# A four-layer graph network: the first two steps of the second attention pass placed between the encoder's last chunks

## The edit

Steps 0 and 1 of the second pass are issued on TensorE among the encoder's last turns: `encode_nodes(1)` now stands ahead of the last chunk's product, `combine(0)` ahead of `encode_nodes(2)` and `combine(1)` ahead of `encode_nodes(3)`. ScalarE keeps the first four turned blocks ahead of the encoder's chunks 6 and 7, makes the tanh of tile 3 directly behind chunk 7, and the tanh of tile 4 before the last blocks are kept; from then on it makes tiles in pairs (5, 6), (7, 8) and so on, and the last by itself, where it was (4, 5) to (30, 31). The order of the slots changes so that the slot in the buffer `xc` comes at step 5, the sixth, where it came at step 4; tiles 3 and 4 wait for steps 0 and 1 instead. The early temporaries of the ELU behind the pass lie in `att[:, 3]` instead of `f1[:, 1]`.

```diff
--- before.py
+++ after.py
@@ -149,7 +149,7 @@
         w_out = wbd_x[:, :, 0:P]
         enc_tmp = [[node_b[:, (NB - 4 + 2 * k) * F:(NB - 2 + 2 * k) * F] for k in range(2)],
                    [row_tmp[0], col_max[:, :, :].rearrange("p a b -> p (a b)")]]
-        early_e, early_r = [f1[:, 1, k * N // 2:(k + 1) * N // 2].rearrange("p (k n) -> p k n", k=2) for k in range(2)]
+        early_e, early_r = [att[:, 3, k * N // 2:(k + 1) * N // 2].rearrange("p (k n) -> p k n", k=2) for k in range(2)]
 
 
         adj_flat = adj_t[:, :, :].rearrange("p b i -> p (b i)")
@@ -241,7 +241,7 @@
 
         def tile_slot(u):
 
-            return u if u < 3 else (0, 3, 1, 2)[(u - 3) % 4]
+            return u if u < 3 else (0, 1, 3, 2)[(u - 3) % 4]
 
         def even_tile(u):
 
@@ -311,11 +311,11 @@
                 sp.wait_ge(spilled[k], 16 * SPILLS[k])
             sp.wait_ge(last_sums, 2)
             for u in range(STEPS):
-                if u == 4:
+                if u == 5:
                     sp.wait_ge(full["emb"], 8)
                     sp.wait_ge(var_ready, EMB_MEASURED)
                 elif u >= 3:
-                    sp.wait_ge(step_done, max(u - 3, 1))
+                    sp.wait_ge(step_done, u - 2 if u < 5 else u - 3)
                 sp.dma_start(odd_tile(u), odd_heads[u:u + 1].rearrange("o p n -> p (o n)")).then_inc(odd_in[u % 4], 16)
             sp.wait_ge(step_done, STEPS)
             sp.dma_start(x_now[:], x.rearrange("(b p) f -> p b f", p=P)).then_inc(in_res, 16)
@@ -422,11 +422,11 @@
                     act.wait_ge(spilled[2], 16 * SPILLS[2])
                 elif u == 2:
                     act.wait_ge(att_done, STEPS - 1)
-                elif u == 4:
+                elif u == 5:
                     act.wait_ge(full["emb"], 8)
                     act.wait_ge(var_ready, EMB_MEASURED)
                 else:
-                    act.wait_ge(step_done, max(u - 3, 1))
+                    act.wait_ge(step_done, u - 2 if u < 5 else u - 3)
                 act.activation(even_tile(u), f1[:, 2 * pair, :], ACT.Tanh, scale=0.5,
                                bias=f2_half[:, j, 2 * pair:2 * pair + 1]).then_inc(tanh_done, 1)
 
@@ -502,20 +502,23 @@
             act.wait_ge(enc_bias_ready, 1)
             for k in range(6):
                 encode_parts(k)
-            keep_emb((0,))
+            keep_emb((0, 1, 2, 3))
             encode_parts(6)
-            keep_emb((1,))
             encode_parts(7)
-            keep_emb((2, 3, 4, 5))
+            even_tanh(3)
+            keep_emb((4, 5))
+            even_exp(3)
+            even_tanh(4)
             act.wait_ge(elu_done, 8)
             keep_emb((6, 7))
-            even_tanh(3)
-            even_exp(3)
-            for u in range(4, STEPS, 2):
+            even_exp(4)
+            for u in range(5, STEPS - 1, 2):
                 even_tanh(u)
                 even_tanh(u + 1)
                 even_exp(u)
                 even_exp(u + 1)
+            even_tanh(STEPS - 1)
+            even_exp(STEPS - 1)
             act.wait_ge(out_bias_ready, 1)
             act.wait_ge(step_done, STEPS - 3)
             elu_parts("yw", lambda k: out_bias[:, 0:1], range(NC), early_tmp=True)
@@ -1369,14 +1372,15 @@
             for f in range(FB):
                 encode_half(6, f)
             encode_nodes(0)
+            encode_nodes(1)
             pe.wait_ge(enc_bias_ready, 1)
             for f in range(FB):
                 encode_half(7, f)
-            for i in range(1, NC - 1):
-                encode_nodes(i)
             combine(0)
-            encode_nodes(NC - 1)
-            for u in range(1, STEPS):
+            encode_nodes(2)
+            combine(1)
+            encode_nodes(3)
+            for u in range(2, STEPS):
                 if u == 6:
                     pe.wait_ge(out_scaled, FB)
                     pe.wait_ge(kept["emb"], 5)
```

## What the kernel has to compute

```python
Xh = X.reshape(n, H, D).transpose(1, 0, 2)
Xw = jnp.einsum('hnd,hde->hne', Xh, W)
f1 = jnp.einsum('hnd,hd->hn', Xw, V[:, 0, :, 0])
f2 = jnp.einsum('hnd,hd->hn', Xw, V[:, 1, :, 0])
sig = jax.nn.sigmoid(f1[:, :, None] + f2[:, None, :])
att = masked softmax of sig over the rows of adj
Xa = jnp.einsum('hij,hjd->hid', att, Xw)              # first pass
Xn = _batchnorm(Xc, enc_bn_gamma, enc_bn_beta)        # Xc is Xa, n x F
emb = _mlp_block(Xn, enc_mlp_W, enc_mlp_b, ...)       # batchnorm(elu(Xn @ W.T + b) + Xn): the encoder
Y = jnp.einsum('hij,hjd->hid', att, Yh)               # second pass, Yh is emb by heads
Y = jnp.einsum('hnd,hed->hne', Y, W)
Yc = jax.nn.elu(Yc)                                   # Yc is Y, n x F
out = _mlp_block(Yc, dec_mlp_W, dec_mlp_b, ...)
```

## Where the time went without the edit

| | |
|---|---|
| time, median of 3 runs | 873.25 us (872.96 to 873.38) |
| profiled execution, its own time | 870.59 us |
| its span | 868.8 us |
| TensorE busy | 819.4 us (94%) |
| VectorE busy | 594.7 us (68%) |
| ScalarE busy | 522.8 us (60%) |
| mean granted TensorE clock | 0.986 |

### One profiled run, no edit

One profiled execution on the slowest core, in us unless ns is written; L12 is line 12 of the kernel. 1 busy time (PEld: TensorE's weight loads), 2 busy tenths in 40 slices (PEclk: granted clock), 3 DMA queues, 4 the chain that ended last, 5 costly groups with the idle time before them and its releaser, 6 DMA issues.

```text
span 868.8 us, 9995 instructions
## 1 busy us (share of the span) xinstructions
PE 819.4 (94%) x4046; PEld 491.9 (57%) x4046; DVE 594.7 (68%) x953; ACT 522.8 (60%) x417; POOL 27.3 (3%) x36
## 2 busy tenths in 40 slices
PE   7999977999989899998999999999999999989996
PEld 3232211333225333332478885778888888878886
DVE  3889878886658776768973245786698687855233
ACT  5999999999997799997876511011011110135530
POOL 0000000003000000000010000000000000000001
PEclk9899999999999999999999999999999999999999
DMA  5777764433343578764000000000000000000001
GB/s 220 293 291 288 281 235 174 178 159 137 142 165 126 220 269 289 287 247 165 24 1 1 1 0 1 1 0 1 1 1 1 0 1 1 1 1 0 25 25 49
DMA packets 17820, 93.44 MB, mean 108 GB/s; under 512 B 1904, under 2 KB 7024, under 8 KB 7152
## 3 DMA queue, kind: packets, MB, share of 16 engines
q1 hardware_dynamic: 17232, 92.68, 28.6%
q10 hardware_dynamic: 544, 0.13, 0.1%
HBM read 57.16 MB, written 35.65 MB: 107 GB/s over the span
## 4 chain that ended last, share of the span: by engine, by line
PE 51%; ACT 33%; issue 7%; DVE 7%; DMA 0%; POOL 0%; ACTq 0%; POOLq 0%; DVEq 0%
PE ps L1555 13%; PE ps L1528 13%; PE ps L1428 12%; ACT big L408 10%; ACT big L415 6%; ACT x_now L408 4%; PE ps L1457 3%; ACT x_now L430 3%; ACT x_now L415 2%; ACT x_now L436 2%; PE ps L1496 2%; PE ps L1285 1%; ACT big L430 1%; PE ps L1507 1%; ACT big L436 1%
## 5 line engine op out<-in xcount | busy, mean ns | idle before, releaser
L589 ACT ACTIVATE f_all<-f_all 128x1024 f32<-128x1024 f32 x32 | 33.8, 1057 | 207.6 <-DVE f_all L1042 205.8
L647 DVE TENSOR_TENSOR big<-big,adj_t 128x1024 f32<-128x1024 f32 x88 | 101.9, 1220 | 24.7 <-ACT big L415 24.7
L1555 PE MATMUL ps<-node_a,f_all 128*128 128x257 f32 x512 | 115.5, 383 | 2.5 <-ACT f_all L589 2.5
L1528 PE MATMUL ps<-big 128*128 128x256 f32 x512 | 111.8, 379 | 0.0
L1555 PEld LDWEIGHTS ps<-node_a,f_all 128*128 128x128 f32 x512 | 97.5, 192 | 17.1 <-issue 2.7
L1239 PE MATMUL ps<-big,node_b 128*64 128x512 f32 x352 | 87.7, 619 | 17.8 <-DVE big L647 17.7
L1528 PEld LDWEIGHTS ps<-big 128*128 128x128 f32 x512 | 96.7, 190 | 12.9
L533 ACT ACTIVATE wide<-adj_t 128x1024 fp32r<-128x1024 bf16 x64 | 65.5, 1086 | 43.4 <-PE ps L1428 34.5
L1285 PE MATMUL ps<-big,node_b 128*64 128x512 f32 x264 | 90.1, 601 | 0.8 <-DVE big L682 0.8
L408 ACT ACTIVATE big<-f_all,f_half 128x2048 f32<-128x2048 f32 x44 | 85.5, 1987 | 0.1
L415 ACT ACTIVATE big<-big 128x2048 f32<-128x2048 f32 x44 | 81.4, 1894 | 0.1
(11 more groups left out here) (226 smaller groups left out, 1163.4 us busy)
## 6 DMA issues: line engine op xcount, KB each, us to landing
big<-odd_heads SPq DMA_DIRECT2D x25, 1024.0 KB, 4.8
odd_heads<-big SPq DMA_DIRECT2D x22, 1024.0 KB, 4.1
node_a<-in_adjT SPq DMA_DIRECT2D x16, 1024.0 KB, 5.2
odd_heads<-x_now SPq DMA_DIRECT2D x10, 1024.0 KB, 4.2
f_all<-odd_heads SPq DMA_DIRECT2D x7, 1024.0 KB, 4.8
x_now<-in_x SPq DMA_DIRECT2D x1, 2048.0 KB, 8.3
w_all<-in_weights SPq DMA_DIRECT2D x1, 1792.0 KB, 9.5
out<-x_now SPq DMA_DIRECT2D x3, 512.0 KB, 2.9
```

The lines of the kernel that those rows point to most:

```text
L647: v.tensor_tensor(tile[:, o:o + N // 2], tile[:, o:o + N // 2], adj_t[:, t % NB, o:o + N // 2], ALU.mult).then_inc(mask_done, 1)
L1528: mm = pe.matmul(ps[:, k % 4, b * ICH:(b + 1) * ICH], feat_1[:, f, (2 * k + b) * P:(2 * k + b + 1) * P], feat_2[:, f, n * ICH:(n + 1) * IC ...
L1555: mm = pe.matmul(ps[:, 4 + b, 0:F + 1], prob_t[:, n % 2, j, b * P:(b + 1) * P], vals[:, j, :], start=j == 0, stop=j == NB - 1)
```

## Expected

ScalarE was taken to pace the second pass at 3.69 us a step, against TensorE's 3.45. Its 3.3 us lead shrinks to 2.2 at step 20; the tail adds 0.5 to 0.8: 2.9 less, 870.3 us, range 868.3 to 872.7.

## Measured

About level: a run takes 0.32% less time than it did.

| | before | changed |
|---|---|---|
| time, median of 9 runs | 872.13 us (867.16 to 873.51) | 869.29 us (867.01 to 870.12) |
| ratio to before, 95% interval | | 0.9968 (0.9954 to 0.9983) |
| profiled execution, its own time and span | 870.59, 868.8 us | 870.12, 868.3 us |

The change makes the kernel faster by 0.32%, about 2.8 us; the interval is 1.5 to 4.0 us. The two profiled spans differ by only 0.5 us, which has to be explained first. Two lines from ScalarE's timelines show why: the first tanh of the first pass, before and then changed (start us, us, instruction, [idle before <- releaser]).

A forecast was written before the change was run, and what follows sets the result against it.

The forecast's parts named there:

- The first step earlier: TensorE, start of the second attention pass: step 0 runs once four blocks are kept, near 282.0 instead of 284.27.
- Tile 3 in ScalarE's gap: ScalarE, ahead of the second attention pass: a tanh fills the 5.11 us idle, so tile 3 begins at 285.5, not 291.3.
- The encoder's end: Three drains of about 0.5 us ahead of the last two chunks make it, and the variance, about 1.5 us later.
- A lead of one tile less 0.4, or 3.3 us: ScalarE, second pass: tiles up to step 6 finished at 302.9, where those up to step 5 finished at 302.5.
- What it was put down to: ScalarE in the second pass: its idle gap filled with a tanh, counted as leading by 3.3 us.
- Part of the lead lost at step 20: TensorE waits for VectorE, which first takes the first pair's result (2.40 us); start about 359.1 instead of 361.28, leaving 2.2 us.
- The tail behind a single last tile, 0.5 to 0.8 us: End of the second pass: a single last tile instead of a pair gives some 0.5 to 0.8 us more.
- The way to a slower end: Second pass: low clock, late variance and new pairing together give 874.8 us; chance of a slower kernel 0.10.
- a lower clock in two steps: TensorE's first two steps of the second pass fall at the lower clock, 1.7 us more each.
- a held fifth tile: ScalarE, second pass: the late variance holds the fifth tile; no separate size given.
- a stall behind the head outputs: Second pass: the new pairing stalls tanh 26 behind the head outputs; no separate size given.

## Looking back

### Why the prediction was right, and the step that it left out

The prediction was 870.3 us, with 868.3 to 872.7 as its range, and a gain of 2.9 us in the second attention pass. The changed kernel took 869.29 us against 872.13, a ratio of 0.9968 (0.9954 to 0.9983). That is 2.84 us less, with an interval of 1.5 to 4.0. The forecast time was counted from 873.25 us, the median of three runs; nine runs gave 872.13. In the traces the stretch from ScalarE's first encoder chunk to its first widening copy behind the ELUs went from 156.27 to 152.90 us, 3.37 us less.

**The main cause has two halves.** One is ScalarE: it makes the tanh of tile 3, and soon that of tile 4, in a gap in which it stood idle for 5.11 us. The other is TensorE's clock: before, TensorE waited twice ahead of the pass (0.83 and 1.57 us) and then ran its first step at the lower level, 5.35 us instead of 3.65. With only filler products put into these waits of the kernel before, the clock was at 1.00 and the stretch was 154.58 us: 1.69 of the 3.37 us are the clock's. The other 1.68 us are what the change gives at an equal clock. The lower clock comes and goes: TensorE's old order had it in two of three traces without filler, the new order in none of five. So how often the timed executions of the kernel before paid the 1.69 us isn't known.

**The first step earlier: right.** It was expected 2.3 us earlier, once four turned blocks are kept. Behind the first encoder chunk it began at 10.56 us instead of 12.86.

**Tile 3 in ScalarE's gap: right.** Expected 5.8 us earlier, measured 14.26 instead of 19.87 us behind the first chunk, 5.6 us. Of these 1.7 are the clock's: at the full clock the old kernel began it at 18.18. The encoder's end came later, as said: the variance was there 1.2 us later, where 1.5 was expected.

**A lead of one tile less 0.4, or 3.3 us: near, but by the clock.** ScalarE was done with tile 6 at 30.96 us behind the first chunk, where before it was done with tile 5 at 31.11, so the lead was a whole tile of 3.69 us and a little more. Against the kernel before at the full clock, which was done with tile 5 at 29.42, the lead was 3.69 - 1.54 = 2.15 us.

**What it was put down to: incomplete.** The prediction counted the first step at 3.5 us in its new place (from 282.0 to the tanh at 285.5) and never said that this takes the full clock; it named the lower clock only as what could go wrong. So it gave ScalarE's early tile the whole lead. That is the step that failed: at an equal clock the change is worth 1.68 us, not 2.9. The sum came out near because the clock's 1.69 us lay unnamed in it, and that is luck.

**Part of the lead lost at step 20: right in kind.** There TensorE waits for a mask that VectorE makes only after it has taken the first pair's result (2.39 us). The lead was expected to shrink to 2.2 us. Step 20 began 87.21 us behind the first chunk; in the kernel before it was 89.87 as first traced and 88.17 at the full clock. So the lead was 2.66 us with the clock's share in it and 0.96 without. The 0.96 and another 0.72 behind step 20 make up the 1.68 us. With VectorE's taking moved one step earlier, into idle time of VectorE, the head outputs started 1.44 us earlier and the stretch was 1.44 us shorter. So the loss there is real, and TensorE has no slack from there to the end of the pass; the whole time, at 0.9972 of before, didn't show this gain.

**The tail behind a single last tile, 0.5 to 0.8 us: right in size, but the pairing doesn't pay.** Put alone into the kernel before, the new pairing gave 0.71 us behind step 20. But it makes step 20 start 1.32 us later, so that alone, at an equal clock, it made the stretch 0.61 us longer.

**No part does it alone.** TensorE's new order with the drains ahead, without the early tile, gave a stretch of 156.87 us: at the full clock that is 2.29 us more than the kernel before, as the last drains now wait for the turning behind step 1, and the tanh stands behind them. With tile 3 made early as well it was 154.94, still 0.36 us more than the kernel before at the full clock: tile 4 waited 1.79 us for the variance, because its slot lay in the buffer of the encoded features. With the slots moved, tile 4 made ahead of the variance and the new pairs it is 152.90. So these together turn the rearrangement into a gain; they weren't tried one by one on top of it.

**The way to a slower end** was to be a lower clock in two steps, a held fifth tile and a stall behind the head outputs. Only the stall came: ScalarE stood 0.57 and 1.43 us there, against 1.22 before.

On the clock, the Trainium skill, page "TensorE: Matmul & The Clock Gate", section "What's actually happening", says that activity releases the throttle on TensorE's clock and idleness brings it back, that the engine then has 1.2 or 2.4 GHz and nothing between, and that the monitor runs free of the kernel's start. The traces agree on the two levels and on the part of chance: the granted clock of a window within the first step was 0.50 or 1.00, most products of the first step started either 0.43 or 0.85 us behind the one ahead on the same tile, and the same code fell to the lower level in two of three executions. The two waits stood ahead of it in all three, at 0.82 to 0.83 and 1.57 to 1.58 us.

### What to carry to other kernels

A gap in one engine ahead of a stage that this engine paces can be filled with a unit of its work, but in this kernel that paid only with its instruction stream, its buffers and the other engine's order changed together: the order alone made the stretch longer. And of a tile of 3.69 us made early, 1.68 us reached the end at an equal clock. Follow the lead to the next place where another engine has a fixed lump of work; here 1.44 us of the stretch could still be had by moving one such lump into idle time. Where a short wait of TensorE stands ahead of dense work, read the granted clock of the next few microseconds before giving the whole gain to the schedule.

### What the runs showed of the hardware

- TensorE fell to the lower clock after two waits of 0.83 and 1.57 us between short groups of products, and the first step behind them took 5.24 to 5.35 us instead of 3.65. In a third execution the same waits brought no fall. With nine products of zeros in these waits the clock was at 1.00, in one traced execution.
- The times of whole executions of one kernel differ by more than the change is worth: 35 of the kernel before took 866.98 to 873.56 us. In the traces the differences outside the stretch lie in two places. The first pass began between 13.46 and 17.11 us after the start of the span, later in the four traces with tile 3 made early (15.95 and more) than in the other five (15.60 and less); why is open. The rest behind the stretch took 439.4, 441.1 or 442.8 us. From 765 to 780 us the granted clock was 1.00 in the three traces with 439.4 us and 0.89 in the five with 441.1; in the one with 442.8 it was 0.89 there and 0.94 from 550 to 580 us, where the others had 1.00.
- The stretch itself repeated to 0.1 us in the two kernels traced twice (156.27 and 156.17, 152.90 and 152.89 us), so it can tell 0.6 us apart where the whole time can't.
